# Class stage on a stack of two row halves with three buffers, and a filling matmul in the last unit's steps

### What is the reference?

```python
def _L0_ffn_ref(x, g_info, W_qkv, W_proj, b_proj):
    ...
    pos = sim > 0.9
    logits = jnp.einsum('bqhd,bkhd->bhqk', q * scale, k)

    def masked_attn(tok_mask):
        key_mask = jnp.concatenate([jnp.ones((Bx, REG), bool), tok_mask], axis=1)
        l = jnp.where(key_mask[:, None, None, :], logits, -jnp.inf)
        a = jax.nn.softmax(l, axis=-1)
        return jnp.einsum('bhqk,bkhd->bqhd', a, v)
    x_pos = masked_attn(pos)
    x_neg = masked_attn(~pos)
    reg_out = (x_pos[:, :REG] + x_neg[:, :REG]) * 0.5
    tok_out = jnp.where(pos[:, :, None, None], x_pos[:, REG:], x_neg[:, REG:])
    out = jnp.concatenate([reg_out, tok_out], axis=1).reshape(Bx, Nx, Cx)
    return out @ W_proj + b_proj
```

### Which lines change?

The class units get a stack of their own, `stc`, in which the even heads lie on partitions 0 to 52 and the odd heads on partitions 64 to 116, with three buffers in place of two. The first pass of a class half takes the odd head before the even one, and in each step of a slot with both passes the four matmuls are issued alternately from the two row halves. The register queries get two tensors, `qxf` and `qxs`, for four head pairs; VectorE copies them in place of GpSimd. The three class units' stacks are loaded ahead. In the last unit, which has no first pass beside it, each step gets one matmul into a free bank whose result is not read.

```diff
         if k == CLASS:
-            return [("full", i) for i in range(HH)] + [("reg", 0)]
+            return [("full", i ^ 1) for i in range(HH)] + [("reg", 0)]
...
+        stc = sb("stc", [P, 3, HP, 2, S], BF16)
+        qxf = sb("qxf", [P, 2, HP, 32], BF16)
+        qxs = sb("qxs", [P, 2, HP, 32], BF16)
...
+                if kind(u) == CLASS:
+                    buf = class_buf(g)
+                    if kind((g - 6) // 2) == CLASS:
+                        sp.wait_ge(scores, HH * (half_no[g - 6] + 1))
+                        sp.wait_ge(filled, turn("reg_scores", g - 6) + 1)
+                    sp.wait_ge(stc_ones, 6)
+                    src = part_scr[u].rearrange("t (d h a) s q -> a (t d) h s q", d=HD, a=2)
+                    for a in range(2):
+                        sp.dma_start(stc[64 * a:64 * a + CLS, buf, h0 // 2:h0 // 2 + PH],
+                                     src[a, :, h0 // 2:h0 // 2 + PH]).then_inc(stack_sem(g), 16)
+                    return
...
+                if n == CLASS0 - 2 and h == 0:
+                    for gg in range(2 * CLASS0, 2 * CLASS0 + 6):
+                        stacks(gg)
                 if n == CLASS0 - 2 and h == 1:
 
-                    stacks(2 * CLASS0)
-                    stacks(2 * CLASS0 + 1)
-                    class_rows(2 * CLASS0)
-                    class_rows(2 * CLASS0 + 1)
-                elif kind((g + 3) // 2) == CLASS and g + 3 > 2 * CLASS0 + 1:
-                    stacks(g + 3)
-                    class_rows(g + 3)
+                    for gg in range(2 * CLASS0, 2 * CLASS0 + 6):
+                        class_rows(gg)
+                elif kind((g + 5) // 2) == CLASS and g + 5 > 2 * CLASS0 + 5:
+                    stacks(g + 5)
+                    class_rows(g + 5)
...
+            def class_scores(g, c, t):
+
+                buf, r, i, h = class_buf(g), 64 * (c % 2), HH * half_no[g] + c, PH * (g % 2) + c // 2
+                return pe.matmul(ps_b[:, i % 2, S * t:S * (t + 1)], stc[r:r + KX, buf, h, 1, t * P:(t + 1) * P],
+                                 stc[r:r + KX, buf, h, 0, :], start=True, stop=True)
+
+            def class_first(g, i, c, t):
+
+                buf, r, no, h = class_buf(g), 64 * (c % 2), chunk_base[g] + i, PH * (g % 2) + c // 2
+                return pe.matmul(ps_a[:, no % 3, S * t:S * (t + 1)], stc[r:r + KC, buf, h, 0, t * P:(t + 1) * P],
+                                 stc[r:r + KC, buf, h, 1, :], start=True, stop=True, skip_group_check=True)
+
+            def both_passes(g, c, i, c2):
+
+                if c == 0:
+                    pe.wait_ge(max_ready[g % 2], max_count(g))
+                    pe.wait_ge(stack_sem(g + 2), stack_count(g + 2))
+                pe.wait_ge(exp_done, HH * half_no[g] + c - 1)
+                pe.wait_ge(max_taken, chunk_base[g + 2] + i - 2)
+                class_scores(g, c, 0)
+                class_first(g + 2, i, c2, 0)
+                class_scores(g, c, 1).then_inc(scores, 1)
+                class_first(g + 2, i, c2, 1).then_inc(max_scores, 1)
...
-                    for j in range(4):
-                        for q in range(2):
-                            last = pe.matmul(bank[32 * j:32 * j + 32, S * q:S * (q + 1)],
-                                             qx[0:KA, buf, h0 + 4 * q + j, :], stk[0:KA, buf, h0 + 4 * q + j, 1, :],
-                                             start=True, stop=True, skip_group_check=True)
+                    for j in range(PH):
+                        last = pe.matmul(bank[32 * j:32 * j + 32, 0:S], qxf[0:64 + KC, buf, h0 // 2 + j, :],
+                                         stc[0:64 + KC, class_buf(g), h0 // 2 + j, 1, :],
+                                         start=True, stop=True, skip_group_check=True)
...
+            def keep_busy(n):
+
+                for i in range(n):
+                    pe.matmul(ps_a[:, i % 3, :], identb[:, :], mask_c[:, :, :].rearrange("p a b -> p (a b)"),
+                              start=True, stop=True, skip_group_check=True)
...
                 for p in range(8):
-                    if g in half_no:
+                    paired = g in half_no and kind(g // 2) == CLASS and g + 2 in chunk_base
+                    if paired:
+                        both_passes(g, p, *[(i, c[1]) for i, c in max_part(g + 2, p)][0])
+                    elif g in half_no:
                         second_pass(g, p)
                     if g + 2 in chunk_base:
-                        for i, chunk in max_part(g + 2, p):
+                        for i, chunk in max_part(g + 2, p)[1 if paired else 0:]:
                             first_pass(g + 2, i, chunk)
+                    if g in half_no and g + 2 not in chunk_base:
+                        if g == 2 * NU - 2 and p == 0:
+                            pe.wait_ge(max_taken, chunk_base[2 * NU - 1] + len(max_chunks(2 * NU - 1)))
+                        keep_busy(1)
...
+            def reg_queries(g):
+                buf, p0 = (g // 2) % 2, PH * (g % 2)
+                dve.wait_ge(stack_sem(g), stack_count(g))
...
+                for dst in (qxf, qxs):
+                    for a in range(2):
+                        last = dve.tensor_copy(dst[64 * a:64 * a + CLS, buf, p0:p0 + PH, 16 * a:16 * a + REG],
+                                               stc[64 * a:64 * a + CLS, class_buf(g), p0:p0 + PH, 0, 0:REG])
+                last.then_inc(qx_ready, 1)
```

More of the change, by code:

```diff
@@ L42, in layer_kernel @@
     KB = MROW + 3
-    NM = NT * HH + 2
+    NM = NT * HH + 1
+    HP = NH // 2
+    PH = HH // 2
+    CROW, XROW, KC, KX = CLS, CLS + 2, CLS + 2, CLS + 5
     RING = 12
@@ L281, in layer_kernel @@
         mt = sb("mt", [3 * NM, 2, P], BF16)
-        px = sb("px", [P, HH, NT, XC])
+        px = sb("px", [P, PH, NT, 2, XC])
         otx = sb("otx", [P, 2, XC])
@@ L300, in layer_kernel @@
         pos = sb("pos", [P, B, NT])
-        cls = sb("cls", [P, NT, 2, B, 2], BF16)
-        cls_t = sb("cls_t", [4 * B, S], BF16)
+        cls = sb("cls", [P, 2, NT, B, 2], BF16)
+        cls_t = sb("cls_t", [2 * B, 2 * S], BF16)
         ps_a = ctx.enter_context(nc.psum_tensor("ps_a", [P, 3, 512], F32))
@@ L339, in layer_kernel @@
         ends_ready, span_ready, cls_ready = map(sem, ["ends_ready", "span_ready", "cls_ready"])
-        class_consts = sem("class_consts")
+        class_consts, stc_ones = sem("class_consts"), sem("stc_ones")
+        class_stack = [sem(f"class_stack{i}") for i in range(6)]
         stored = sem("stored")
@@ L381, in stack_sem @@
         def stack_sem(g):
-            return stack_ready[g % 4]
+            return class_stack[g % 6] if kind(g // 2) == CLASS else stack_ready[g % 4]
         def stack_count(g):
[L387 to L391, removed]
+            if kind(g // 2) == CLASS:
+                return 16 * 4 * (class_no(g) // 6 + 1)
+            return 16 * sum(1 for gg in range(g % 4, g + 1, 4) if live(gg // 2))
         def max_count(g):
@@ L396, in max_count @@
                 if live(gg // 2):
-                    total += 16 * (NT + 1 if kind(gg // 2) == CLASS else NT)
+                    total += 16 * (4 if kind(gg // 2) == CLASS else NT)
             return total
@@ L402, in class_no, with class_buf @@
             return CLASS_HALVES.index(g)
+        def class_buf(g):
+            return (g // 2 - CLASS0) % 3
         def max_store_count(g):
@@ L446, in class_rows @@
             def class_rows(g):
-                u, h0, buf = g // 2, HH * (g % 2), (g // 2) % 2
+                u, p0, buf = g // 2, PH * (g % 2), class_buf(g)
                 wait_cleared(sp, "turn_class", 0)
                 bb = UNITS[u][1]
[L450 to L453, removed]
+                for a in range(2):
+                    r = 64 * a + CROW
+                    c = cls_t[2 * bb:2 * bb + 2, :].unsqueeze(1).broadcast_to([2, PH, 2 * S])
+                    sp.dma_start(stc[r:r + 2, buf, p0:p0 + PH].rearrange("k h s q -> k h (s q)"),
+                                 c).then_inc(stack_sem(g), 16)
             def max_rows(g):
@@ L461, in max_rows @@
                 m = max_scr[g, 0:3 * n].rearrange("(k m) q -> k m q", k=3)
+                if kind(u) == CLASS:
+                    p0 = h0 // 2
+                    v = m[:, 0:NT * HH].rearrange("k (a h t) q -> a k h (t q)", t=NT, a=2)
+                    for a in range(2):
+                        r = 64 * a + XROW
+                        sp.dma_start(stc[r:r + 3, class_buf(g), p0:p0 + PH, 0, :], v[a]).then_inc(max_ready[g % 2], 16)
+                    c = m[:, NT * HH].rearrange("k (h r) -> k h r", h=PH)
+                    for a in range(2):
+                        r = 64 * a + XROW
+                        sp.dma_start(qxs[r:r + 3, buf, p0:p0 + PH, 16 * a:16 * a + 16],
+                                     c[:, :, 16 * a:16 * a + 16]).then_inc(max_ready[g % 2], 16)
+                    return
                 for t in range(NT):
@@ L504, in _ @@
                 if g == 5:
-                    sp.wait_ge(qx_made, 2)
```

(80 more changed lines are left out.)

16 lines of the change are left out of this document (5 added, 11 removed).

### What does the profiler show before the change?

The page is one execution under the profiler, slowest core; times in us unless marked ns, Lnnn a source line. Parts: engine busy times, 40 slices in busy tenths (PEclk is TensorE's granted clock), DMA queues, the critical chain, the costliest instruction groups (busy, mean ns, idle before and its releaser), DMA issues.

```text
span 507.3 us, 13456 instructions
## 1 busy us (share of the span) xinstructions
PE 434.1 (86%) x4914; PEld 295.2 (58%) x4928; DVE 355.5 (70%) x870; ACT 290.7 (57%) x667; POOL 164.5 (32%) x310
## 2 busy tenths in 40 slices
PE   4478988898998998899999997536799999999996
PEld 3246665666665666676676664322466767666753
DVE  4276677777777786888888873546567878877732
ACT  2216665667575666676676657320356757666773
POOL 3912235633333263565565465310000000001000
PEclk9998999999999999999999999655579999999999
DMA  4454746552444243455455411502311322223100
GB/s 109 109 120 119 171 91 130 115 120 54 112 116 107 50 116 87 109 128 148 109 128 147 110 48 53 125 0 67 70 36 38 78 49 63 56 61 68 45 18 13
DMA packets 57861, 44.32 MB, mean 87 GB/s; under 512 B 10194, under 2 KB 55492, under 8 KB 55492
## 3 DMA queue, kind: packets, MB, share of 16 engines
q1 hardware_dynamic: 57268, 43.24, 36.5%
q10 hardware_dynamic: 528, 0.22, 0.2%
HBM read 22.64 MB, written 20.54 MB: 85 GB/s over the span
## 4 chain that ended last, share of the span: by engine, by line
PE 46%; DMA 20%; DVE 12%; issue 8%; ACT 5%; POOL 5%; SPq 4%; POOLq 0%; ACTq 0%; DVEq 0%
DMA stk<-part_scr 10%; PE ps_v L618 9%; PE ps_a L572 9%; PE ps_b L551 8%; DMA stk<-cls_t 5%; DMA max_scr<-mt 4%; DVE nm L926 4%; PE bench L705 2%; PE bench L680 2%; PE ps_a L586 2%; PE bench L681 2%; POOL pr L1132 2%; PE bench L645 1%; PE bench L715 1%; SPq L463 1%
## 5 line engine op out<-in xcount | busy, mean ns | idle before, releaser
L926 DVE TENSOR_REDUCE nm<-ps_a 128x2 f32<-128x512 f32 (+2 forms) x368 | 222.3, 638 | 65.3 <-PE ps_a L572 63.9
L862 ACT ACTIVATE pr<-ps_b 128x384 f32<-128x384 f32 (+1 forms) x384 | 196.6, 529 | 73.4 <-PE ps_b L551 70.5
L572 PE MATMUL ps_a<-stk 96*128 96x256 bf16 (+2 forms) x768 | 134.7, 267 | 13.3 <-DMA stk<-cls_t 8.2
L551 PE MATMUL ps_b<-stk 99*128 99x256 bf16 (+2 forms) x768 | 136.1, 261 | 6.6 <-ACT pr L862 4.5
L618 PE MATMUL ps_v<-pr,vv 128*32 128x256 f32 (+2 forms) x1536 | 90.2, 353 | 4.0 <-POOL pr L1132 2.0
L572 PEld LDWEIGHTS ps_a<-stk 96*128 96x128 bf16 x768 | 73.6, 102 | 33.7 <-DMA stk<-cls_t 11.4
L551 PEld LDWEIGHTS ps_b<-stk 99*128 99x128 bf16 x768 | 63.4, 99 | 32.6 <-ACT pr L862 12.6
L1132 POOL TENSOR_SCALAR_AFFINE_SELECT pr<-pr 128x256 f32<-128x256 f32 (+1 forms) x128 | 63.8, 530 | 43.0 <-ACT pr L862 43.0
L1126 POOL TENSOR_SCALAR_AFFINE_SELECT pr<-pr 128x1024 f32<-128x1024 f32 x32 | 35.3, 1105 | 79.2 <-ACT pr L862 79.2
L618 PEld LDWEIGHTS ps_v<-pr,vv 128*32 128x32 f32 x1536 | 41.6, 110 | 32.5 <-issue 10.5
L586 PE MATMUL ps_a<-mask_w,identb 128*128 128x384 bf16 x128 | 42.0, 328 | 9.6 <-DMA stk<-part_scr 7.9
(11 more groups left out here) (148 smaller groups left out, 505.0 us busy)
## 6 DMA issues: line engine op xcount, KB each, us to landing
stk<-part_scr SPq DMA_DIRECT2D x48, 384.0 KB
part_scr<-parts SPq DMA_DIRECT2D x48, 192.0 KB, 3.0
part_scr<-parts SPq DMA_DIRECT2D x48, 128.0 KB, 2.2
part_scr<-parts SPq DMA_DIRECT2D x48, 64.0 KB, 2.0
stk<-max_scr SPq DMA_DIRECT2D x96, 6.0 KB
ct<-in_ctx_dram SPq DMA_DIRECT2D x8, 128.0 KB, 3.8
out_dram<-xr SPq DMA_DIRECT2D x8, 128.0 KB, 3.7
xr<-in_x_dram SPq DMA_DIRECT2D x1, 768.0 KB, 5.3
```

Source lines behind the costliest of these rows:

```text
L551: last = pe.matmul(ps_b[:, i % 2, at:at + b - a], stk[0:KB, buf, h, 1, t * P:(t + 1) * P], stk[0:KB, buf, h, 0, a:b], start=True, stop=True)
L572: return pe.matmul(dst, stk[0:KA, buf, h, 0, t * P:(t + 1) * P], stk[0:KA, buf, h, 1, a:b], start=start, stop=True, skip_group_check=True)
L862: act.activation(pr[:, i % RING, 0:wd], ps_b[:, i % 2, 0:wd], ACT.Exp, scale=SCALE).then_inc(exp_done, 1)
L926: dve.tensor_reduce(dst, src, AX.X, ALU.max, negate=True).then_inc(max_taken, 1)
```

### How long did it take before?

| what | value |
|---|---|
| median of 3 runs | 513.12 us (512.17 to 513.48) |
| profiled execution: time, span | 509.08 us, 507.3 us |
| TensorE busy | 434.1 us (86%) |
| VectorE busy | 355.5 us (70%) |
| ScalarE busy | 290.7 us (57%) |
| GpSimd busy | 164.5 us (32%) |
| mean granted clock | 0.945 |

### Did it help?

Change in run time: -1.2%.

The changed kernel takes 507.04 us (median of 4 runs, 504.29 to 507.53), the kernel before 512.64 us beside it (511.96 to 513.48). The ratio is 0.988, with a 95% interval from 0.984 to 0.992: 5.6 us less, and not the 16 us that were forecast.

A forecast was written before the change was run, and what follows sets the result against it. The prediction took TensorE to bound the paired part of the class stage, busy 115.26 of 118 us. From 513.1 us it took 12 us there and 4 us at the stage's start: 497 us, range 487 to 507.

The forecast's parts named there:

- the row halves run at once: Paired part of the class stage: score matmuls of both row halves run concurrently, removing up to 41 of 82.7 us.
- TensorE would fall to about 74 of 118 us, below VectorE: Paired part of the class stage: TensorE's busy time drops from 115.26 us to about 74 us, below VectorE's 90.41.
- VectorE then sets the pace: Paired part: VectorE's 97.5 us plus 8 us waiting for TensorE make 106 in place of 118 us, 12 us less.
- the third buffer saves the wait for class rows: Start of the class stage: the third buffer takes away the 3.56 us wait on the chain of waits.
- the fillers, put at nothing in the sum: Filling matmuls of the last unit: they lie in gaps and were given nothing in the sum.
- The strongest way to a slower time: Class stage: less loaded TensorE stays at 0.50 clock; three halves cost 25 us, ending near 522 us; slower given 0.08.

### Why was the prediction wrong?

The forecast was 497 us, 487 to 507; measured were 507.04 us, against 512.64 us before. The direction was right and the gain a third of what was forecast. The main cause of the gain that there was is that the two row halves of the array run at once: in the paired part of the class stage, where the second pass of one half (eight heads of one batch element) runs beside the first pass of a later one, this is worth 2.0 us in every two halves. The main causes of its smallness are two. The four small register copies that VectorE took over cost 0.87 us in every two halves (16.28 us with them, 15.41 us with GpSimd doing them), since TensorE, which stayed 90% busy, and VectorE alternate on the path. And the filling matmuls took back 3.0 us in the last unit.

- **That the row halves run at once: right.** First- and second-pass matmuls start 0.01 us apart, and the first-pass one costs 0.00 us on the chain of waits (what released what, followed back from the last instruction; below, the path). With both passes put into the same row half, two halves took 18.28 us instead of 16.28 us at the same full clock. The Trainium skill says the same in "TensorE: Matmul & The Clock Gate", section "Part 3: Packing small matmuls — row/col tiling": matmuls on different row groups run concurrently and start about 4 ns apart. This trace agrees that they run at once; its starts, 0.01 us apart, are given too coarsely to tell 4 ns.
- **That TensorE would fall to about 74 of 118 us, below VectorE: the step that failed.** It halved the 82.7 us that the two groups of score matmuls showed as busy. A busy time holds the modelled end of each matmul, and matmuls in a row overlap with it, so it was no measure of the path: in two halves of the kernel before, the path had the score matmuls for 45.9% of 17.2 us, 7.9 us, which makes an estimated 54 us over the same 13.6 halves. On the path a step of four score matmuls went from 0.44 us (0.54 to 0.57 us behind some small tasks) to 0.32 us, not to 0.22 us. Around each step the array also changes between the row-half and the full shape: weight loads that follow such a change stand idle for some 0.21 us, where the kernel before loaded several of the same small tasks right behind its scores (ahead of the register scores 2.1 us in 80 us, 0.2 us before). TensorE came to 73.39 us of 81.42 us, 90% busy, 7.34 us in each half and not 5.4 us (74 us over the 13.6 halves of 8.68 us in that stretch).
- **That VectorE then sets the pace, with 97.5 us of work and 8 us of waits: half right, and the size of the waits wrong.** Its work came to 7.19 us in each half, where 7.17 us had been forecast (97.5 us over 13.6 halves). But it stood idle for 0.95 us of each half (81.42 - 71.94 over ten) and not 0.59 us, since it waits for TensorE in turn: 5.7 of the 9.5 us over ten halves end with two of TensorE's small tasks, the turning of a half's values and the output projection. So a half took 8.14 us, where 7.8 us had been forecast (106 / 13.6), and the paired part gained 4.7 to 6.0 us and not 12. The four small copies lie on the path once in two halves: with them on GpSimd an undisturbed half took 0.44 us less, the paired part 99.96 us in place of 106.70 us (1.2 us of it a half at a lowered clock that this run did not have), and the kernel 498.87 us.
- **That the third buffer saves the wait for class rows, 3.56 us: right as far as the chain shows it.** The start of the class stage became 4.0 to 4.2 us shorter, and of the waits for class rows only the first, 1.90 us, is left on the chain. No run changed the buffers alone, so what they are worth apart from the stacks loaded ahead and the passes side by side is not shown.
- **That the fillers, put at nothing in the sum, cost nothing because they lie in gaps: wrong.** The last two halves went from 13.0 to 16.29 us; without fillers they take 13.33 us, and with fillers of the row-half shape, which run beside the scores, 13.35 us. The gaps were there in ScalarE's pace, but a full-shape matmul between two row-half ones had 0.21 us of idle weight load ahead of it, 16 times, and its own time on the path.

The sum by what the traces showed: 4.0 to 4.2 us at the start and 4.7 to 6.0 us in the paired part less 3.3 us in the last unit are 5.3 to 6.9 us; the medians differ by 5.6 us. The two traces as a whole differ by only 2.3 us, since the self and cross layers ended 4.5 us later in that of the changed kernel. Whether the change did that is open, so the agreement of sum and medians is no proof.

The strongest way to a slower time, a clock held low because TensorE is less loaded, came about in the changed kernel's paired part only in small: one half ran at 0.83 on the mean and took 1.2 us longer, the rest ran at 1.00. It came about at full size in the kernel with both passes in one row half, where TensorE was not less busy but more: 0.57 over 56 us with TensorE busy for 54.64 us of them, and 553.38 us for the kernel. The forecast's reason, a less loaded TensorE, does not explain that; what does is not shown.

### What carries over to other kernels?

Price a gain from running matmuls side by side by their starts on the chain of waits, not by halving a group's busy time, and look at the weight loads where the array changes its shape around them. When the bottleneck engine gets faster, small work moved to the next busiest engine comes onto the path: here four copies of 0.17 us in each half cost 0.87 us in two halves, 5.7 us over 13, about as much as the paired part had gained, and GpSimd could take them. A matmul that is only there to keep an engine busy should run beside the work, in the row half that the work leaves free: here full-array ones cost 3.0 us and row-half ones nothing. And it should be added only where the trace shows a low clock. No run had the copies on GpSimd and the fillers mended at once.

### What did the runs show of the hardware that was not expected?

- A full-array matmul between row-half ones: 0.21 us of idle weight load ahead of it, 16 of 16 times, and 3.0 us for the 16 of them; a row-half one beside them costs nothing that can be seen (13.35 us for the last unit, 13.33 us without fillers).
- Score matmuls of both passes in one row half at a time: a granted clock of 0.57 on the mean for 56 us, with TensorE busy 97% of that time (54.64 of 56.11 us), where the same work dealt to both halves ran at 0.98 on the mean over the 13 halves of the paired part. In two other stretches of two halves each the kernel with one row half at a time ran at 1.00. The cause was not isolated.
